# A state-space loop with the drives made on TensorE and the product with C moved to GpSimd

### What is the reference?

```python
def _ssm_core(u, in_w, conv_w, conv_b, xproj_w, dt_w, dt_b, A_log, Dp, out_w):
    ...
    xc = jax.nn.silu(xc)
    proj = xc @ xproj_w
    dtp = proj[..., :DTR]
    Bm = proj[..., DTR:DTR + DS]
    Cm = proj[..., DTR + DS:]
    delta = jax.nn.softplus(dtp @ dt_w + dt_b)
    A = -jnp.exp(A_log)
    dA = jnp.exp(delta[..., None] * A)
    dBu = (delta * xc)[..., None] * Bm[:, :, None, :]

    def step(h, inp):
        dA_t, dBu_t, C_t = inp
        h = dA_t * h + dBu_t
        return (h, jnp.einsum('bds,bs->bd', h, C_t))
    ...
    y = jnp.moveaxis(ys, 0, 1) + xc * Dp
    y = y * jax.nn.silu(z)
    return y @ out_w
```

### Which lines change?

The work of a step is dealt out anew. GpSimd no longer makes the drives. TensorE first turns `dx` (six 128x128 blocks for each channel tile, stored back over `dx`), and GpSimd and VectorE build, for each state, six diagonal 128x128 matrices with B on the diagonal, from columns of B that TensorE projects once more in turned form (`b_projected`). In each step six fp32 matmuls of a turned block of `dx` (weights, 128x128) with a diagonal (128 columns) write the drive to one of two PSUM buffers (`make_drive`). VectorE only scans, into one of four state buffers in SBUF; the decays move from PSUM to SBUF. GpSimd multiplies the state by the row of C, and the 16 rows of C are spread and stored ahead of the loop, where the rows of B were before. TensorE adds up the states as before.

```diff
@@ -1311,7 +1311,7 @@
 
         NT = B * NS
         HT = NT // 2
-        RINGS, DECAYS = 4, 2
+        RINGS, DECAYS, DRIVES, CHUNK = 4, 2, 2, NT // P
         conv_w = sb("conv_w", [P, CT, DCONV])
         conv_b = sb("conv_b", [P, CT])
         xproj_w = sb("xproj_w", [P, CT, RANK])
@@ -1328,13 +1328,18 @@
         LOW = 64
         parts = sb("parts", [P, NT], F32R)
         pick = sb("pick", [P, RANK], F32R)
-        b_rows = sb("b_rows", [P, DS, NT])
+        c_rows = sb("c_rows", [P, DS, NT])
+
+        b_cols = sb("b_cols", [P, CHUNK, DS])
+        b_diag = sb("b_diag", [P, DS, CHUNK, P])
         banks = [psum[:, i, :] for i in range(8)]
 
-        decay = [psum[:, 4 + 2 * i:6 + 2 * i, :].rearrange("p a n -> p (a n)")[:, 0:NT] for i in range(DECAYS)]
-        c_row = psum[:, 2:4, 0:HT]
-
-        drive = [sb(f"drive{i}", [P, NT]) for i in range(RINGS)]
+        drive = [psum[:, 4 + 2 * i:6 + 2 * i, :].rearrange("p a n -> p (a n)")[:, 0:NT] for i in range(DRIVES)]
+        turned_bank = psum[:, 6:8, :].rearrange("p a n -> p (a n)")[:, 0:NT]
+
+        decay = [sb(f"decay{i}", [P, NT]) for i in range(DECAYS)]
+        state = [sb(f"state{i}", [P, NT]) for i in range(RINGS)]
+
 
         dx = xi[:, :, :, :].rearrange("p c b t -> p (c b t)")[:, 0:CT * NT].rearrange("p (c n) -> p c n", c=CT)
 
@@ -1356,10 +1361,15 @@
...
@@ -1393,18 +1403,22 @@
 
             pool.memset(parts[:, :].bitcast(F32), 0.0).then_inc(blank, 1)
             pool.memset(pick[:, :].bitcast(F32), 0.0).then_inc(blank, 1)
+
             for ct in range(CT):
+                for s in range(4 * ct, 4 * ct + 4, 2):
+                    pool.wait_ge(b_cols_stored, 1)
+                    pool.tensor_tensor(b_diag[:, s, :, :], ident[:, :].unsqueeze(1).broadcast_to([P, CHUNK, P]),
+                                       b_cols[:, :, s:s + 1].broadcast_to([P, CHUNK, P]),
+                                       ALU.mult).then_inc(diag_done_p, 1)
                 pool.wait_ge(delta_done, ct + 1)
                 pool.tensor_tensor(dx[:, ct, :], delta[:, ct, :], xc[:, ct, :], ALU.mult).then_inc(dx_done, 1)
-            pool.wait_ge(dx_done, CT)
             for n in range(CT * DS):
-                ct, s = n // DS, n % DS
-                if ct == 0:
-
-                    pool.wait_ge((b_stored_a, b_stored_v)[s % 2], s // 2 + 1)
-                if n >= RINGS:
-                    pool.wait_ge(summed, n - RINGS + 1)
-                pool.tensor_tensor(drive[n % RINGS][:, :], dx[:, ct, :], b_rows[:, s, :], ALU.mult).then_inc(drive_done, 1)
+                s = n % DS
+                if n < DS:
+                    pool.wait_ge((c_stored_a, c_stored_v)[s % 2], s // 2 + 1)
+                pool.wait_ge(scanned, n + 1)
+                pool.tensor_tensor(state[n % RINGS][:, :], state[n % RINGS][:, :], c_rows[:, s, :],
+                                   ALU.mult).then_inc(read_out, 1)
 
         @block.scalar
         def _(act):
@@ -1431,19 +1445,19 @@
                 act.wait_ge(dt_biased, 2 * ct + 2)
                 if ct >= 2:
                     act.wait_ge(delta_done, ct - 1)
-                part = drive[ct % 2][:, :]
+                part = state[ct % 2][:, :]
                 nc.scalar.activation(part, delta[:, ct, :], ACT.Abs).then_inc(soft, 1)
                 act.wait_ge(soft, 3 * ct + 1)
                 nc.scalar.activation(part, part, ACT.Exp, scale=-1.0).then_inc(soft, 1)
                 act.wait_ge(soft, 3 * ct + 2)
                 nc.scalar.activation(part, part, ACT.Ln, bias=1.0).then_inc(soft, 1)
 
-            for r in range(0, DS, 2):
+            for s in range(0, DS, 2):
+                act.wait_ge(spread, s + 1)
                 for h in range(2):
-                    act.wait_ge(spread, 2 * r + h + 1)
-                    i = nc.scalar.activation(b_rows[:, r, h * HT:(h + 1) * HT], banks[2 * (r % 4) + h][:, 0:HT],
+                    i = nc.scalar.activation(c_rows[:, s, h * HT:(h + 1) * HT], banks[2 * (s % 3) + h][:, 0:HT],
                                              ACT.Copy)
-                i.then_inc(b_stored_a, 1)
+                i.then_inc(c_stored_a, 1)
             act.wait_ge(a_ready, 1)
             act.wait_ge(delta_done, CT)
             act.wait_ge(zeroed, 1)
@@ -1451,7 +1465,7 @@
                 ct, s = n // DS, n % DS
                 if n >= DECAYS:
                     act.wait_ge(scanned, n - DECAYS + 1)
-                nc.scalar.activation(decay[n % DECAYS].rearrange("p (b t) -> p b t", b=B)[:, :, 1:NS],
+                nc.scalar.activation(decay[n % DECAYS][:, :].rearrange("p (b t) -> p b t", b=B)[:, :, 1:NS],
                                      delta[:, ct, :].rearrange("p (b t) -> p b t", b=B)[:, :, 1:NS], ACT.Exp,
                                      scale=a_neg[:, ct, s:s + 1]).then_inc(decay_done, 1)
 
@@ -1485,21 +1499,35 @@
             dve.wait_ge(proj_hi_done, 2)
             dve.tensor_tensor(parts[LOW:LOW + RANK, :], proj[:, :], parts[0:RANK, :].bitcast(F32),
                               ALU.subtract).then_inc(proj_split, 1)
+            dve.wait_ge(b_projected, 1)
+            dve.tensor_copy(b_cols[:, :, :].rearrange("p c s -> p (c s)"),
+                            banks[6][:, 0:CHUNK * DS]).then_inc(b_cols_stored, 1)
+            for i in range(DECAYS):
+
+                z = dve.memset(decay[i][:, :].rearrange("p (b t) -> p b t", b=B)[:, :, 0:1], 0.0)
+            z.then_inc(zeroed, 1)
+
+            def store_turned(ct):
+                dve.wait_ge(dx_turned, ct + 1)
+                dve.tensor_copy(dx[:, ct, :], turned_bank).then_inc(dx_T_stored, 1)
+
             for ct in range(CT):
                 dve.wait_ge(soft, 3 * ct + 3)
-                dve.scalar_tensor_tensor(delta[:, ct, :], delta[:, ct, :], 0.0, drive[ct % 2][:, :],
+                dve.scalar_tensor_tensor(delta[:, ct, :], delta[:, ct, :], 0.0, state[ct % 2][:, :],
                                          ALU.max, ALU.add).then_inc(delta_done, 1)
-            for r in range(1, DS, 2):
+                for s in range(4 * ct + 1, 4 * ct + 4, 2):
+                    dve.wait_ge(b_cols_stored, 1)
+                    dve.tensor_tensor(b_diag[:, s, :, :], ident[:, :].unsqueeze(1).broadcast_to([P, CHUNK, P]),
+                                      b_cols[:, :, s:s + 1].broadcast_to([P, CHUNK, P]),
+                                      ALU.mult).then_inc(diag_done_v, 1)
+                if ct > 0:
+                    store_turned(ct - 1)
+            for s in range(1, DS, 2):
+                dve.wait_ge(spread, s + 1)
                 for h in range(2):
-                    dve.wait_ge(spread, 2 * r + h + 1)
-                    i = dve.tensor_copy(b_rows[:, r, h * HT:(h + 1) * HT], banks[2 * (r % 4) + h][:, 0:HT])
-                i.then_inc(b_stored_v, 1)
-
-            dve.wait_ge(b_stored_a, DS // 2)
-            dve.wait_ge(b_stored_v, DS // 2)
-            for i in range(DECAYS):
-                z = dve.memset(decay[i].rearrange("p (b t) -> p b t", b=B)[:, :, 0:1], 0.0)
-            z.then_inc(zeroed, 1)
+                    i = dve.tensor_copy(c_rows[:, s, h * HT:(h + 1) * HT], banks[2 * (s % 3) + h][:, 0:HT])
+                i.then_inc(c_stored_v, 1)
+            store_turned(CT - 1)
 
             def finish(ct):
 
@@ -1515,16 +1543,14 @@
 
             for n in range(CT * DS):
                 ct, s = n // DS, n % DS
+                if n >= RINGS:
+                    dve.wait_ge(summed, n - RINGS + 1)
                 dve.wait_ge(decay_done, n + 1)
                 dve.wait_ge(drive_done, n + 1)
-                dve.tensor_tensor_scan(drive[n % RINGS][:, :], decay[n % DECAYS], drive[n % RINGS][:, :], 0.0,
+                dve.tensor_tensor_scan(state[n % RINGS][:, :], decay[n % DECAYS][:, :], drive[n % DRIVES], 0.0,
                                        ALU.mult, ALU.add).then_inc(scanned, 1)
                 if s == 1 and ct > 0:
                     finish(ct - 1)
-                dve.wait_ge(scanned, n + 1)
-                dve.wait_ge(c_spread, n + 1)
-                h = drive[n % RINGS][:, :].rearrange("p (a t) -> p a t", a=2)
-                dve.tensor_tensor(h, h, c_row, ALU.mult).then_inc(read_out, 1)
             finish(CT - 1)
             for b in range(B):
                 dve.wait_ge(out_projected, 2 * b + 1)
@@ -1552,35 +1578,69 @@
                         pe.wait_ge(dt_biased, n - 3)
                     pe.matmul(banks[2 + n % 4][:, 0:HT], dt_w[:, ct * P:(ct + 1) * P],
                               proj[0:DTR, h * HT:(h + 1) * HT], start=True, stop=True).then_inc(dt_projected, 1)
+                if ct == 0:
+                    for c in range(CHUNK):
+                        for k in range(CT):
+                            i = pe.matmul(banks[6][:, c * DS:(c + 1) * DS], xc[:, k, c * P:(c + 1) * P],
+                                          xproj_w[:, k, DTR:DTR + DS], start=(k == 0), stop=(k == CT - 1))
+                    i.then_inc(b_projected, 1)
```

(71 more changed lines are left out.)

### What did one profiled run look like?

One profiled execution on the slowest core, in us unless ns is written; L12 is line 12 of the kernel. 1 busy time (PEld: TensorE's weight loads), 2 busy tenths in 40 slices (PEclk: granted clock), 3 DMA queues, 4 the chain that ended last, 5 costly groups with the idle time before them and its releaser, 6 DMA issues. The chain is left out here.

```text
span 1911.5 us, 30641 instructions
## 1 busy us (share of the span) xinstructions
PE 1654.2 (87%) x12438; PEld 1266.1 (66%) x12438; DVE 1221.1 (64%) x1434; ACT 727.5 (38%) x970; POOL 424.3 (22%) x254
## 2 busy tenths in 40 slices
PE   5999989999989999989999997287357776999999
PEld 4777767777767777767777775165133334788888
DVE  4686586586586576586576585634579994644444
ACT  3444354344354334344334333122353331334332
POOL 4200041000041000041000000110056661445552
PEclk9999999999999999999999999597579998799999
DMA  4000120000120000120000000100000001111100
GB/s 151 12 18 1 45 73 1 12 18 1 37 81 1 12 18 1 35 81 4 12 10 10 1 1 4 54 1 0 15 0 1 1 0 34 67 56 44 55 11 23
DMA packets 43357, 47.89 MB, mean 25 GB/s; under 512 B 5200, under 2 KB 30672, under 8 KB 43232
## 3 DMA queue, kind: packets, MB, share of 16 engines
q1 hardware_dynamic: 43232, 46.07, 7.8%
HBM read 45.02 MB, written 1.05 MB: 24 GB/s over the span
## 5 line engine op out<-in xcount | busy, mean ns | idle before, releaser
L493 DVE TENSOR_REDUCE xa_maxes<-psum 128x2 f32<-128x1024 f32 (+1 forms) x288 | 332.5, 1162 | 267.3 <-PE psum L674 267.3
L419 ACT ACTIVATE xa_probs<-psum 128x1024 f32<-128x1024 f32 x272 | 269.0, 1026 | 323.9 <-PE psum L707 311.1
L514 DVE TENSOR_TENSOR xa_prob_sum<-xa_prob_sum,xa_probs 128x1024 f32<-128x1024 f32 x240 | 308.9, 1287 | 11.2 <-ACT xa_probs L419 10.4
L719 PE MATMUL psum<-xa_probs,xa_vals 128*64 128x256 f32 x2176 | 263.1, 385 | 2.1 <-DVE xa_heads_T L528 1.6
L719 PEld LDWEIGHTS psum<-xa_probs,xa_vals 128*64 128x64 f32 x2176 | 146.5, 136 | 93.0 <-issue 23.9
L344 POOL TENSOR_TENSOR xa_w_lo<-xa_stage,xa_w_hi 128x768 fp32r<-128x768 f32 x16 | 31.9, 1994 | 617.0 <-ACT xa_w_hi L379 617.0
L606 PE MATMUL psum<-xa_wv_hi,xa_ctx_hi 128*128 128x256 f32 x512 | 148.9, 291 | 21.3 <-DVE xa_maxes L493 18.6
L701 PE MATMUL psum<-xa_q_hi,xa_k_hi 64*128 64x256 f32 x1088 | 156.5, 284 | 0.6 <-issue 0.6
L705 PE MATMUL psum<-xa_q_hi,xa_k_lo 64*128 64x256 f32 x1088 | 154.6, 280 | 0.0
L707 PE MATMUL psum<-xa_neg_max,xa_ones 64*128 64x256 f32 x1088 | 154.5, 280 | 0.0
L703 PE MATMUL psum<-xa_q_lo,xa_k_hi 64*128 64x256 f32 x1088 | 154.0, 279 | 0.0
(11 more groups left out here) (273 smaller groups left out, 3482.8 us busy)
## 6 DMA issues: line engine op xcount, KB each, us to landing
xa_ctx_in<-in_ctxT_dram SPq DMA_DIRECT2D x32, 512.0 KB, 3.7
xa_stage<-in_L_xattn_Wk_dram SPq DMA_DIRECT2D x32, 128.0 KB, 2.3
xa_stage<-in_L_xattn_Wv_dram SPq DMA_DIRECT2D x16, 256.0 KB, 3.0
ex_raw<-in_L_ffn_w_gate_dram SPq DMA_DIRECT2D x8, 512.0 KB, 3.6
ex_raw<-in_L_ffn_w_up_dram SPq DMA_DIRECT2D x8, 512.0 KB, 4.5
ex_raw<-in_L_ffn_w_down_dram SPq DMA_DIRECT2D x8, 512.0 KB, 3.5
xa_stage<-in_L_xattn_Wq_dram SPq DMA_DIRECT2D x16, 128.0 KB, 2.3
X<-in_x_dram SPq DMA_DIRECT2D x1, 1024.0 KB, 5.4
```

The source lines that it names most:

```text
L419: nc.scalar.activation(probs[:, n % RING, :], S[:, 2 * (n % 2):2 * (n % 2) + 2, :].rearrange("p h q -> p (h q)"), ACT.Exp, scale=HD ** -0. ...
L493: dve.tensor_reduce(maxes[:, qt, :, g:g + 1], max_banks(v, g, qt)[:, :, 0:group_keys(g)[1]], AX_X, ALU.max).then_inc(max_reduced, 1)
L514: dve.tensor_tensor(prob_sum[:, :], prob_sum[:, :], probs[:, n % RING, :], ALU.add).then_inc(summed, 1)
L719: i = pe.matmul(O[half[h], 0:N1], vals[:, 2 * j + t, lanes:lanes + HD], probs[:, n % RING, (2 * h + t) * N1:(2 * h + t + 1) * N1], start=( ...
```

### What were the times without the change?

| | |
|---|---|
| median of 3 runs | 1912.25 us (1909.6 to 1913.94) |
| the profiled execution | 1913.26 us, span 1911.5 us |
| mean granted TensorE clock | 0.944 |
| PE busy (matmul) | 1654.2 us, 87% |
| DVE busy | 1221.1 us, 64% |
| ACT busy | 727.5 us, 38% |
| POOL busy | 424.3 us, 22% |

### Faster or slower?

Slower: a run takes 0.53% more time than it did.

The kernel became slower by 0.5%: 1922.98 us median (1917.88 to 1924.44, 7 runs) against 1912.25 us (1909.43 to 1914.73, 7 runs), a ratio of 1.0053 with a 95% interval of 1.004 to 1.0067. That is 10.7 us.

What follows compares the result with a forecast made beforehand. The loop's bound was to move from VectorE to TensorE at 173 us as before; 3 us for the projection, 3 to 4 before the first scan and 0.9 at the end made about 7 us slower: 1918 us, range 1906 to 1936.

Steps and rivals of the forecast that it cites:

- The loop: First to last scan: 168 us for 63 steps plus 5 us at tile changes, 173 us, as before.
- A step: In the loop: the limit moves from VectorE to TensorE, 2.6 to 2.7 us a step, nearly what VectorE took before.
- a 128-column fp32 instruction with weights of its own: TensorE's drive in each step: about 0.11 us each with the load hidden, twelve instructions in 1.3 us.
- the changes of tile: In the loop, where VectorE's finish holds up scan and drive: 5 us in all.
- four of VectorE's finishes: Kernel before: the 64 scans start between 1408.6 and 1581.7 us, 2.75 us apart with the four finishes included.
- The projection of B: Ahead of the loop on TensorE: 48 small instructions, nearer 9 us, hiding in about 5.7 us per tile of ScalarE; 3 us lost.
- The diagonals and turned stores: Before the first scan: two diagonals and a turned store on VectorE, last turned store and first drive add 3 to 4 us.
- The end: After the last scan: GpSimd takes 0.9 us more than VectorE did.
- a condition for a faster kernel: TensorE keeps 2.56 us a step, tile changes cost nothing, projection hides: loop saves 12 us, time 1905 us; faster 0.17.

### Why the prediction of a somewhat slower kernel was right, and where its steps were off

**The main cause.** The change wins 5.3 us in the loop and loses 16.6 us ahead of it, between the stage's first matmul and its first scan. The loss is mostly two pieces of preparation on the way to the first scan: the projection of B in turned form on TensorE, and the diagonal matrices in VectorE's queue, slowed by GpSimd. The changed kernel took 1922.98 us and the kernel before 1912.25 us. With the projection cut to a quarter, the changed kernel took 1916.03 us; with two sets of diagonals in place of 16, 1915.77 us; with both, 1908.70 us, 0.18% below the kernel before. The two savings add, and what is then left of the loss is 2.1 us.

**The loop, forecast to stay where it was.** The mechanism held: VectorE gave up the product with C, and TensorE became the limit at nearly the same time a step. A step had been put at 2.6 to 2.7 us and is 2.63 us; a 128-column fp32 instruction with weights of its own goes by every 0.11 us (twelve in 1.33 us, 1451.11 to 1452.44), its load hidden, as the forecast had estimated from the transposes of the self-attention. TensorE is busy 48.87 of 50 us. The sum for the loop was 173 us, 168 for the steps and 5 for the changes of tile, and it measured 167.8 us. The 63 steps are 165.7 us (63 x 2.63), 2.3 us less than counted; the changes of tile cost 4.8 us, as counted; and the first three gaps between scans are 2.6 us shorter than three steps, which the forecast did not count: two drives lay ready, and TensorE had no sum to make yet. So there was a gain of 5.3 us where none was forecast. (The forecast put four of VectorE's finishes between the first scan and the last of the kernel before; there are three, where the gap is 4.55 us in place of 2.65. The total of 173.1 us that it used is right.)

**The projection of B, forecast to lose 3 us.** It lost 7.6 us. The forecast let 9 us of projection hide behind 5.7 us of ScalarE's work. The 48 instructions took 9.70 us, 0.20 us each at a mean granted clock of 0.54 in that stretch (most of it at the lower level, 1.2 GHz). Their length was nearly right, and the overlap was the step that failed. They began only after the first tile's own step input, so ScalarE had but 4.6 us of work left (1369.8 to 1374.4); and behind them TensorE had still to make the second tile's input. ScalarE stood still for 6.72 and 0.70 us. With a quarter of the projection the first scan came 7.6 us sooner.

**The diagonals and turned stores, forecast to lose 3 to 4 us.** They lost about 9 us (16.6 less 7.6), of which 7.0 us went with fourteen of the sixteen sets. The forecast counted two diagonals, two stores and the first drives at 3 to 4 us together, which leaves no more than VectorE's 0.95 us alone for a diagonal. VectorE's eight diagonals took 2.03 us on average (16.0 us in all), because GpSimd was building its own and making `dx` at the same time; the last delta came 2.4 us late behind those of the tile ahead, and the copies of the rows of C behind two more. When VectorE built all sixteen, with GpSimd left only the product of delta, the median was 0.946 us. And one diagonal on each engine took 2.14 us on GpSimd and 2.23 us on VectorE where they overlapped, 1.48 and 0.95 us where they did not.

The Trainium skill, page "SBUF — State Buffer", section "Who interferes with whom", states that a VectorE instruction with two SBUF inputs contends with a GpSimd instruction that reads SBUF, and that one with at most one SBUF input, outside the two-port modes, does not. The traces agree on both: a diagonal from two SBUF operands took 0.945 us at best and 2.23 us at the median beside GpSimd, while the scan, with one operand in SBUF and one in PSUM, took 1.754 us at the median beside GpSimd's products, and 1.75 us for the first one (1421.19 us), which ran before GpSimd's first product (1423.09 us).

**The end, forecast to lose 0.9 us.** It did: from the last scan's start to the output projection there were 6.55 us (1581.7 to 1588.25) and are 7.48 us (1589.0 to 1596.48). The output projection behind it gave it back, with 15.25 us in place of 16.89 us, at a granted clock of 1.00 in place of 0.90; TensorE had been busy 48.87 of 50 us in the loop (1450 to 1500 us), where before it was busy 34.85 of 50. No run tests that link by itself. From the last scan to the end of the span the kernel is 0.5 us shorter.

**The sum.** Forecast were about 7 us (which would make 1919 us; the forecast said 1918), and measured 10.7 us. The two mis-sized terms ahead of the loop were together 10 us too low. The loop came out 5.3 us better than forecast and the end 1.4 us better. That the total missed by only about 4 us is therefore in part luck, as the errors were of opposite sign. The forecast also named a condition for a faster kernel: 2.56 us a step, changes of tile at no cost, and a projection that hides. Measured were 2.63 us, 4.8 us for the changes, and 7.6 us for the projection, the part of it that failed most.

### What carries over to other kernels?

Work that is moved to make a loop even has a price ahead of the loop: look in the trace at who waits at that place, at the granted clock there, and at the order of the queue the new instructions enter, before sizing the gain of the loop. A long run of small matmuls should not stand in TensorE's queue between two inputs that another engine needs in turn. Sharing products of two SBUF operands between VectorE and GpSimd gained little here while both ran: eight diagonals beside GpSimd's eight cost VectorE 16.0 us, and all sixteen 20.7 us; the whole kernel took 3.5 us longer that way.

### What did the runs show of the hardware that was not expected?

The slowing was on both engines. A GpSimd diagonal took 1.47 us at best and 2.17 us at the median beside VectorE, GpSimd's product of delta 1.81 us before and 2.45 to 2.52 us beside the diagonals, and VectorE's 0.95 us became 2.23 us. The first two diagonals of each engine, and GpSimd's product behind them, show how:

```profile
1379.70 0.95 DVE L1516 SCALAR_TENSOR_TENSOR ss_delta<-ss_delta,ss_state 128x768 f32<-128x768 f32 x1
1379.84 4.30 POOL L1410 TENSOR_TENSOR ss_b_diag<-ident,ss_b_cols 128x768 f32<-128x768 f32 x2 [42.95 <-DVE ss_b_cols L1503]
1380.57 4.38 DVE L1520 TENSOR_TENSOR ss_b_diag<-ident,ss_b_cols 128x768 f32<-128x768 f32 x2
1384.10 2.52 POOL L1414 TENSOR_TENSOR xi<-ss_delta,ss_xc 128x768 f32<-128x768 f32 x1
```

One by one, they ended at 1380.65 (VectorE), 1381.99 (GpSimd), 1382.80 (VectorE), 1384.14 (GpSimd), 1384.95 (VectorE) and 1386.62 us (GpSimd). Each ended 1.34, 0.81, 1.34, 0.81 and 1.67 us after the one before it on the other engine, which is 0.13 to 0.14 us less than its shortest time (1.47, 0.95 and 1.81 us). So these spans look like turns of one whole instruction each with a small overlap: the four diagonals took 4.30 us (1380.65 to 1384.95), against 4.84 us one after the other at their shortest (2 x 0.95 and 2 x 1.47). Spans on GpSimd are rough, so the size of the overlap stays open.
